# Second attention with stacked heads on row halves, the division inside its loop, and the last two linear layers as one pipeline over token tiles

**Profile.** How to read it: one execution, slowest core, us unless ns; L and a number is a source line. 1 busy time by engine, 2 the same in 40 slices (tenths; PEclk the granted TensorE clock), 3 DMA queues, 4 the chain that set the end, 5 groups by cost and what they waited for, 6 DMA issues and landing times. The chain is left out here.

```text
span 1814.4 us, 22682 instructions
## 1 busy us (share of the span) xinstructions
PE 1600.4 (88%) x8326; PEld 1086.5 (60%) x8326; DVE 1078.5 (59%) x1730; ACT 813.5 (45%) x1470; POOL 181.8 (10%) x156
## 2 busy tenths in 40 slices
PE   6949999999999999694699989694899999999377
PEld 4636677667776676583588878582455555553254
DVE  5836666666666665353534346437788888880465
ACT  5325666665666665220422222210366666668110
POOL 2831211121111110000000000001500000000000
PEclk9969999999999999897799999896699999999588
DMA  3242122111211111443212110458332222300201
GB/s 123 93 156 65 62 75 81 62 62 60 93 63 60 59 46 53 159 128 63 91 68 69 35 47 1 145 197 144 102 49 41 45 42 41 54 7 8 56 0 47
DMA packets 69519, 129.41 MB, mean 71 GB/s; under 512 B 7444, under 2 KB 36885, under 8 KB 67974
## 3 DMA queue, kind: packets, MB, share of 16 engines
q1 hardware_dynamic: 69416, 128.05, 24.9%
HBM read 89.88 MB, written 38.04 MB: 71 GB/s over the span
## 5 line engine op out<-in xcount | busy, mean ns | idle before, releaser
L1635 DVE TENSOR_REDUCE ah_half_max<-ah_ring 128x1 f32<-128x512 f32 x512 | 318.3, 684 | 71.7 <-PE ah_ring L1532 71.7
L958 DVE TENSOR_REDUCE mh_minus_max<-mh_score 128x1 f32<-128x128 f32 (+7 forms) x256 | 193.7, 757 | 197.5 <-PE mh_score L772 197.3
L1611 ACT ACTIVATE ah_probs<-ah_score 128x1024 f32<-128x1024 f32 x256 | 248.9, 1022 | 121.2 <-PE ah_score L1549 121.1
L1532 PE MATMUL ah_ring<-ah_k_stack,ah_q_stack 128*128 128x512 f32 x512 | 209.3, 465 | 23.9 <-DMA ah_q_stack<-rows_scratch 22.2
L882 ACT ACTIVATE mh_probs<-mh_score,mh_minus_max 128x128 f32<-128x128 f32 (+7 forms) x256 | 189.8, 742 | 36.7 <-DVE mh_minus_max L958 34.3
L1532 PEld LDWEIGHTS ah_ring<-ah_k_stack,ah_q_stack 128*128 128x128 f32 x512 | 94.1, 200 | 150.5 <-DVE ah_half_max L1635 112.6
L1549 PE MATMUL ah_score<-ah_q_stack,ah_k_stack 128*128 128x512 f32 x512 | 163.3, 405 | 4.3 <-DMA ah_q_stack<-ah_minus_max 4.3
L768 PE MATMUL mh_score<-kt_hi,mh_q_hi 128*128 128x512 f32 (+3 forms) x384 | 152.5, 397 | 2.3 <-ACT mh_probs L882 2.3
L1563 PE MATMUL ah_mix<-ah_probs,ah_v 128*32 128x512 f32 x1024 | 136.3, 605 | 0.6 <-ACT ah_probs L1611 0.6
L770 PE MATMUL mh_score<-kt_hi,mh_q_lo 128*128 128x512 f32 (+3 forms) x384 | 132.7, 346 | 0.0
L769 PE MATMUL mh_score<-kt_lo,mh_q_hi 128*128 128x512 f32 (+3 forms) x384 | 132.1, 344 | 0.0
(11 more groups left out here) (236 smaller groups left out, 2948.8 us busy)
## 6 DMA issues: line engine op xcount, KB each, us to landing
mh_w<-in_w_pairs SPq DMA_DIRECT2D x16, 896.0 KB, 5.6
x<-in_w_inner SPq DMA_DIRECT2D x14, 768.0 KB, 4.2
pe_scratch<-fr_pe_out SPq DMA_DIRECT2D x4, 2048.0 KB, 6.6
mh_pe<-pe_scratch SPq DMA_DIRECT2D x16, 512.0 KB, 4.0
mh_spread<-inverse_scratch SPq DMA_DIRECT2D x64, 128.0 KB, 2.9
a_scratch<-mh_mixed SPq DMA_DIRECT2D x32, 256.0 KB, 2.3
a_in<-a_scratch SPq DMA_DIRECT2D x8, 1024.0 KB, 5.9
ah_q_stack<-qk_scratch SPq DMA_DIRECT2D x48, 128.0 KB
```

The lines of the kernel that those rows point to most:

```text
L958: nc.vector.reduce_max(minus_max[:, s % 4:s % 4 + 1], score_ps[s % 2][:, base:base + width], AX.X, negate=True).then_inc(max_ready, 1)
L1532: nc.tensor.matmul(ring[place % 3][:], q_stack[a][:, head, t * P:(t + 1) * P], k_stack[a][:, head % 2, half * BANK:(half + 1) * BANK], sta ...
L1611: nc.scalar.activation(probs[:, 2 * (u % 2) + pair, :], score_ps[pair][:].rearrange("p e n -> p (e n)"), ACT.Exp, scale=MHA_SCALE).then_in ...
L1635: nc.vector.reduce_max(half_max[:, g % 2, head, t, half:half + 1], ring[ring_place(g, n) % 3][:], AX.X).then_inc(max_taken, 1)
```

**Timings so far.**

| | before |
|---|---|
| median of 3 runs | 1815.2 us (1813.78 to 1821.69) |
| the profiled execution, its span | 1816.54 us, 1814.4 us |
| mean granted clock | 0.927 of full |
| busy | PE 88%, DVE 59%, ACT 45%, POOL 10% |
| first maximum of the second attention starts | 1246.5 us |
| last maximum ends | 1632.6 us |
| last share copied out (end of the head loop) | 1675.6 us |
| first DMA of `mha_ratios` | 1689.0 us |
| `reduce_max` of 128x512 | 512 of them, 318.3 us busy |
| exponential of 128x1024 | 256 of them, 248.9 us busy |
| output projection matmuls; last layer's | 480 to 533 ns; 405 to 441 ns each |
| VectorE in the norm blocks: moments, aggregate, scale, add | 697, 182, 810, 692 ns |

**Task.**

```python
def attn(x, qkvw, qkvb, ow, ob):                 # third sublayer, 32 heads of 16
    q, k, v = heads(x @ qkvw + qkvb)             # x is [1, 1024, 512]
    scores = einsum('bhqd,bhkd->bhqk', q, k) / sqrt(16)      # no mask
    probs = softmax(scores)
    ctx = einsum('bhqk,bhkd->bhqd', probs, v)
    return merge(ctx) @ ow + ob

def last(x, qweight, scales, zeros, bias):       # fourth sublayer
    w = (qweight - zeros) * scales               # by groups of 32
    return einsum('bsi,oi->bso', x, w) + bias

x = x + layernorm(attn(layernorm(x), ...))
x = x + layernorm(last(layernorm(x), ...))
```

**Modification.**

- The q stack loses the zero rows and the clearing ahead of it. Maxima and scores are matmuls over 48 and 49 rows, on partitions 0 to 63 or 64 to 127 by head.
- Maxima are taken per half of the query rows (32 of them, half a group): the reduction gives the negative directly, VectorE joins the halves of the keys and transposes in blocks of 32, and four DMAs put the rows into the stack. The maxima are 48 ahead of the scores, not a group and more; 36 come before the first score, not 68.
- The shares go from the output tile to an SBUF tile; VectorE inverts the sums, they go through DRAM to be spread over 16 partitions each, and GpSimd multiplies and splits into parts within the loop. `mha_ratios` is gone. GpSimd splits the later weights in four parts, in the first four groups.
- `mha_tail` takes the place of the ratios and of the two norm blocks: per token tile output projection, norm, residual, norm, transposes, last linear layer, norm, residual, with several tiles under way. ScalarE does the scaling of the norms. Bias is one matmul of two rows, not two of one.

The core of the diff:

```diff
...
+    def put(self, sp, g, half, out, out_taken):
+        rows, cols = self.place(g, half)
+        sp.wait_ge(out_taken, NHALF * g + half + 1)
+        wait(sp, self.ready, NHALF * (g - 1) + half + 1)
+        sp.dma_start(self.sums[half][:], out[HD:P:2 * HD, g % 2, cols]).then_inc(self.sums_in[half], 16)
+        for n in range(4):
+            first = rows.start + n * HD
+            sp.dma_start(self.c[first:first + HD, cols], out[2 * HD * n:2 * HD * n + HD, g % 2, cols]).then_inc(self.c_in[half], 16)
...
+    def invert(self, dve, b):
+        g, half = divmod(b, NHALF)
+        dve.wait_ge(self.sums_in[half], 16 * (g + 1))
+        wait(dve, self.inverse_out[half], 16 * g)
+        self.nc.vector.reciprocal(self.inverse[half][:], self.sums[half][:]).then_inc(self.inverse_ready, 1)
...
+    def spread_inverse(self, sp, g, half):
+        rows, cols = self.place(g, half)
+        sp.wait_ge(self.inverse_ready, NHALF * g + half + 1)
+        sp.dma_start(self.inverse_rows[g, half], self.inverse[half][:]).then_inc(self.inverse_out[half], 16)
+        sp.wait_ge(self.inverse_out[half], 16 * (g + 1))
+        wait(sp, self.ready, NHALF * (g - 2) + half + 1)
+        heads = self.inverse_rows[g, half].rearrange("(n t) q -> n (t q)", n=4).unsqueeze(1)
+        sp.dma_start(self.spread[rows, cols], heads.to_broadcast([4, HD, BANK])).then_inc(self.spread_in[half], 16)
...
+    def divide(self, pool, g, half):
+        rows, cols = self.place(g, half)
+        b, k = NHALF * g + half, g // 2
+        pool.wait_ge(self.c_in[half], 64 * (g + 1))
+        pool.wait_ge(self.spread_in[half], 16 * (g + 1))
+        self.nc.gpsimd.tensor_tensor(self.c[rows, cols], self.c[rows, cols], self.spread[rows, cols], ALU.mult
+                                     ).then_inc(self.multiplied, 1)
+        pool.wait_ge(self.multiplied, b + 1)
+        self.nc.gpsimd.tensor_copy(self.hi[rows, k, cols], self.c[rows, cols]).then_inc(self.hi_ready, 1)
+        pool.wait_ge(self.hi_ready, b + 1)
+        self.nc.gpsimd.tensor_tensor(self.lo[rows, k, cols], self.c[rows, cols], self.hi[rows, k, cols].bitcast(F32), ALU.subtract
+                                     ).then_inc(self.ready, 1)
+        pool.wait_ge(self.ready, b + 1)
...
+def mha_heads(nc, io, scratch, later, shares):
...
+        HALF_MAX = 4 * NT
+        NMAX = NHALF * HALF_MAX
+        TOTAL = NMAX * GROUPS
+        PER_UNIT = NMAX // NUNIT
+        LEAD = 4 * PER_UNIT
+        FIRST = HALF_MAX + 4
+        STACK_DMAS = 12
+        q_stack = [sb(f"q_stack{i}", [P, 2, S], F32R) for i in range(DEPTH)]
...
                 for p in range(2):
-                    for kind, stack, parts in ((0, q_stack[a][:, 2 * p:2 * p + 2, :], (0, 0, 1)), (1, k_stack[a][:], (0, 1, 0))):
+                    for kind, stack, parts in ((0, q_stack[a], (0, 0, 1)), (1, k_stack[a], (0, 1, 0))):
                         for n, part in enumerate(parts):
                             sp.dma_start(stack[64 * p + n * HD:64 * p + (n + 1) * HD, :, :].bitcast(F32),
                                          qk_rows[part, kind, g, p]).then_inc(stacks_in[a], 16)
-                    row = 64 * p + MAX_ROW
-                    sp.dma_start(q_stack[a][row:row + 1, 2 * p:2 * p + 2, :].bitcast(F32), rows_01[0:1, 0:2]
-                                 ).then_inc(stacks_in[a], 16)
                 wait(sp, mixed, NUNIT * (g - DEPTH + 1))
                 sp.dma_start(v[a][:], v_rows[:, :, 4 * g * 2 * HD:4 * (g + 1) * 2 * HD]).then_inc(v_in[a], 16)
 
...
+            def put_max(g, half):
+                sp.wait_ge(rows_ready, NHALF * g + half + 1)
+                for head in range(4):
+                    p, c = divmod(head, 2)
+                    row = 64 * p + PARTS
+                    sp.dma_start(q_stack[g % DEPTH][row:row + 1, c, half * BANK:(half + 1) * BANK].bitcast(F32),
+                                 rows[half][4 * head:4 * head + 4, :]).then_inc(rows_in[half], 16)
...
+                shares.spread_inverse(sp, g - 1, 0)
+                shares.put(sp, g - 1, 1, out, out_taken)
+                if DEPTH <= g + 2 < GROUPS:
+                    load(g + 2)
+                put_max(g, 1)
+                shares.spread_inverse(sp, g - 1, 1)
+                if g <= ND:
+                    load_weights(g - 1)
+                if g == ND + 1:
+                    put_bias()
+                shares.put(sp, g, 0, out, out_taken)
                 if g + 1 < GROUPS:
-                    put_max(g + 1)
-                if g + DEPTH < GROUPS:
-                    load(g + DEPTH)
-                store(g)
-            for a in range(2):
-                sp.wait_ge(ctx_out[a], 64 * GROUPS // 2)
+                    put_max(g + 1, 0)
+            shares.spread_inverse(sp, GROUPS - 1, 0)
+            shares.put(sp, GROUPS - 1, 1, out, out_taken)
+            sp.wait_ge(bias_in, 32)
...
+            for g in range(GROUPS):
+                shares.divide(pool, g, 0)
+                if g < ND:
+                    split_weights(g)
+                if g + 1 < GROUPS:
+                    shares.divide(pool, g, 1)
...
+            def maximum(m):
+                g, n = divmod(m, NMAX)
+                t, c, half, p = n // 8, n // 4 % 2, n // 2 % 2, n % 2
                 a = g % DEPTH
-                t, head, half = n // 8, n // 2 % 4, n % 2
-                place = ring_place(g, n)
                 if n == 0:
-                    wait(pe, stacks_in[a], 16 * (STACK_DMAS * (g // DEPTH + 1) + 2))
-                free_place(pe, place - 3)
-                nc.tensor.matmul(ring[place % 3][:], q_stack[a][:, head, t * P:(t + 1) * P],
-                                 k_stack[a][:, head % 2, half * BANK:(half + 1) * BANK], start=True, stop=True
-                                 ).then_inc(max_ready, 1)
-
...
+            def one_maximum(m):
+                wait(pe, max_taken, m - 2)
+                maximum(m).then_inc(max_ready, 1)
+
+            def scores(g, u, c):
                 a = g % DEPTH
                 half, j = divmod(u, NT)
-                if u == 0 and pair == 0:
-                    wait(pe, max_row_in, 32 * (g + 1))
-                wait(pe, probs_ready, 2 * (NUNIT * g + u) + pair - 1)
-                for e in range(2):
-                    last = nc.tensor.matmul(score_ps[pair][:, e, :], k_stack[a][:, e, j * P:(j + 1) * P],
-                                            q_stack[a][:, 2 * pair + e, half * BANK:(half + 1) * BANK], start=True, stop=True)
+                if j == 0 and c == 0:
+                    pe.wait_ge(rows_in[half], 16 * 4 * (g + 1))
+                wait(pe, probs_ready, 2 * (NUNIT * g + u) + c - 1)
+                for p in range(2):
+                    rows = stack_rows(p, PARTS + 1)
+                    last = nc.tensor.matmul(score_ps[c][:, p, :], k_stack[a][rows, c, j * P:(j + 1) * P],
+                                            q_stack[a][rows, c, half * BANK:(half + 1) * BANK], start=True, stop=True)
                 last.then_inc(scores_ready, 1)
...
-                while done[0] < min(upto, NMAX * GROUPS):
-                    g, n = divmod(done[0], NMAX)
-                    maximum(g, n)
-                    if n == LATE - 1 and g:
-                        turn_max(g - 1)
+                while done[0] < min(upto, TOTAL):
+                    one_maximum(done[0])
                     done[0] += 1
 
-            maxima(NMAX + LATE)
+            maxima(FIRST)
             for g in range(GROUPS):
                 for u in range(NUNIT):
-                    ahead = PER_UNIT * (NUNIT * (g + 1) + min(u + AHEAD, u * (NUNIT + AHEAD) // NUNIT + 1 if g == 0 else NUNIT + AHEAD))
+                    n = NUNIT * g + u
+                    upto = min(FIRST + 7 * n, HALF_MAX + LEAD + PER_UNIT * n)
                     scores(g, u, 0)
-                    maxima(ahead + 1)
+                    maxima(upto + 2)
                     scores(g, u, 1)
-                    maxima(ahead + 2)
+                    maxima(upto + 3)
                     if u:
                         mix(g, u - 1)
                     elif g:
                         mix(g - 1, NUNIT - 1)
-                    maxima(ahead + PER_UNIT)
-                    if g == GROUPS - 2 and u == NUNIT - AHEAD:
-                        turn_max(GROUPS - 1)
+                    maxima(upto + 7 if n < 4 else upto + 4)
             mix(GROUPS - 1, NUNIT - 1)
...
-            for i in range(DEPTH):
-                nc.vector.memset(q_stack[i][:].bitcast(F32), 0.0).then_inc(q_clear, 1)
...
-def mha_ratios(nc, io, scratch, c_hi, c_lo):
+            def take_one(m):
+                dve.wait_ge(max_ready, m + 1)
+                nc.vector.reduce_max(minus_half[:, m:m + 1], ring[:, m % 3, :], AX.X, negate=True).then_inc(max_taken, 1)
+
+            def join(b):
+                half = b % NHALF
+                if b < NHALF:
+                    dve.wait_ge(cleared, NHALF)
+                dve.wait_ge(max_taken, HALF_MAX * (b + 1))
```

(175 more changed lines are left out.)

241 lines of the change are left out of this document (110 added, 131 removed).

**Effect.** Run time went down by 4.8%.

| | before | after |
|---|---|---|
| median | 1817.6 us (4 runs, 1813.8 to 1821.7) | 1730.5 us (4 runs, 1724.8 to 1738.5) |
| ratio | | 0.9524, 95% interval 0.9478 to 0.9569 |
| span of the profiled execution | 1814.4 us | 1730.0 us |
| first maximum starts | 1246.5 | 1242.8 |
| first score matmul starts | 1291.8 | 1269.3 |

The two profiled executions differ by 84.4 us. The loop ends 26.6 us earlier. From there to the end 138.8 us became 81.0 us, which is the other 57.8 us.

The account below looks back on a forecast made before the run. With the array's halves overlapping, VectorE's maxima were to bound the loop. From 1815 us, 65 came off for the loop and 41 for the tail, giving some 1708 us, range 1672 to 1755 us.

Parts of the forecast that it names:

- an earlier first maximum: Start: without memsets and zero rows the first maximum comes about 5 us earlier, near 1242 us.
- The halves of the array run side by side: Head loop: matmuls on different row halves overlap, so TensorE needs about 2 us a unit instead of 3.04.
- the kernel without the overlap: Head loop: if the halves do not overlap, the loop saves only about 30 us; total about 1743 us.
- VectorE becomes the limit: Head loop: VectorE, at 2.48 us a unit for four maxima, sets the pace instead of TensorE.
- The sum for the loop: VectorE: 317 us of maxima, about 20 extra work, about 7 low clock; last maximum near 1586 instead of 1632 us.
- the 7 allowed: Head loop: about 7 us of VectorE time lost while the clock is low, at 0.69 in that stretch.
- the feared case: Thin matmuls keep the clock low through the loop: 3.7 us a unit on TensorE, about 1830 us; any slower result 0.07.
- The end of the loop: After the last maximum twelve units remain at about 2.1 us; the loop ends near 1611 instead of 1675.6 us.
- The tail: From the loop's end to the kernel's end: about 98 us instead of 139, saving 41.
- the changeover: Between loop and tail: 13.4 us before the change, and the new kernel keeps a changeover.
- The pipeline: Tail, both linear layers: about 6 us a tile, eight tiles and the fill 70 us, low clock some 15 more.

**Why the prediction was right, and where its steps missed.**

The forecast was 1708 us with a range of 1672 to 1755 us; 1730.5 us were measured. Direction and mechanism held, and two sizes were off in opposite directions.

**The main cause.** The kernel became 87 us faster because two stretches shrank. After the attention loop 138.8 us became 81.0 us: there is no store of the shares to DRAM to wait for, no reading back and no section for the ratios, and the two linear layers run as one pipeline. With the two norm blocks put back one after the other the kernel took 1754.7 us instead of 1730.5, so the pipeline is worth 24 us and the rest of the 57.8 us, some 32 us, is what is gone from between. The loop itself ended 26.6 us earlier. With maxima and scores over all 128 rows again the kernel took 1746.9 us, so the thin matmuls, over 48 and 49 rows, are worth 16 us by the medians. By the profiled executions the 26.6 us are 10.6 from thin matmuls, 12.2 from the new schedule (36 maxima ahead of the first score, not 68, an attribution that no run tests apart) and 3.7 from an earlier first maximum. The forecast put those last at 5 us, for the clearing that is gone; but the first maximum started anywhere from 1241.5 to 1247.9 us in versions that clear nothing, so that reason is not shown.

**The halves of the array run side by side: right.** A maximum and a score on different halves start within 0.01 us, and the unit went from 3.04 to 2.69 us. With maxima and scores over all 128 rows no two started closer than 0.22 us, and the unit was 3.04 us again. This agrees with the Trainium skill, "TensorEngine Tiling (Array Packing)", section "Key Properties", by which different tiles can load weights and multiply in parallel. The forecast priced the kernel without the overlap at 1743 us, and with full rows it took 1746.9; there too two misses cancelled, as its loop ended 13 us earlier than before, not 30, and its tail was shorter than forecast.

**VectorE becomes the limit: nearly right, with its waits 39 us too small.** The sum for the loop took 317 us of maxima, 20 us of extra work and 7 us of low clock, and put the last maximum at 1586 us; it was taken at 1624 us. The maxima measured 318 us, and joins, transposes and reciprocals 1.25 us each time (0.17 + 0.83 + 0.25), 20 us for sixteen. What failed was the waiting. VectorE stood idle for 60.9 us ahead of maxima, 14.5 us of it before the first, so 46.4 us against the 7 allowed, which accounts for the 38 us that the last maximum was late. Of the 46.4 us, 19.8 fell in stretches at full clock and 26.6 at half. There are two sources:

- At full clock each unit leaves 0.22 us. Follow one freed bank of the three that hold products for VectorE: 0.11 us pass until TensorE starts the maximum's matmul that takes it, 0.43 us until the mix behind it starts, 1.0 us until the next maximum's matmul starts and 0.53 us until VectorE can take that, 2.07 us in all; the three banks give VectorE only 3 x 0.62 = 1.86 us of work. Over some 100 units that is 22 us, near the 20 measured at full clock. The forecast took the two engines as independent, and they share three banks and one order. That this chain is the cause is read from the timeline; a version with mixes of one pass does not show it, since its clock was at half throughout the loop.
- The clock. The forecast had the low clock end soon, as before. It lasted 35 us after the first score, and the clock fell to half four times later. With all 128 rows it was full within 8 us of the first score and never fell. So the feared case, thin matmuls at half clock, came true in part: for some stretches and not for the whole loop. The price of that case was under-estimated: it took 3.7 us for a unit at half clock and 1830 us in all, and the units that did run at half clock took 4.16 us. Over 116 units that is 53 us more, some 1880 us, by an estimate from these rows.

**What the waits trigger.** With the loads of later groups left out the kernel took 1720.2 us, with no wait on the rows of the maxima and one fall of the clock instead of several. The loads fill the queues for 10 us and transfers behind them land late. TensorE paused for 1.8 and 1.4 us on such rows (near 1397 and 1494 us), and the clock was then at half for 10 and 7 us. No term of the sum had this. Letting the rows go ahead of the loads is no cure: it took 1755.9 us.

**The end of the loop: right.** Twelve units were to take 25 us after the last maximum; 25.4 us were measured.

**The tail: 17 us too long.** It was put at 98 us and took 81.0. The step that failed is the changeover, carried over at 13.4 us; it took 3.8 us. Before, the copies to DRAM, moving at 18 to 26 GB/s until 1690 us, held the section open, and the change takes them away. The pipeline was put at 85 us and took 77.2. Its clock was 0.91 from the loop's end on, with TensorE busy for 62.9 of 81.0 us; the norm blocks before ran at 0.70 (1700 to 1760 us) and 0.87 (1760 to 1815 us).

**The two misses cancel in part.** 38 us too little for the loop and 17 us too much for the tail leave 21 us, and 1730.5 is 22 us over 1708. That the total came this close is in part luck.

**What to carry to other kernels.**

When a change makes one engine faster, work out the new loop with its buffers and its order, not only with each engine's busy time: add up the path from a freed buffer through everything that the in-order engine does before it fills the next one, and compare it with the work that the buffers hold. Before handing a gap between two sections on as a constant, look what ends it; here 10 of its 13 us were a store that the change removed. With one queue for all transfers, moving a late one ahead of a large load makes the load wait for it and the transfers behind the load later still, and if one of them holds up the limiting engine the loss is larger than the gain (25 us here).

**What the hardware did that was not expected.**

- At the start of the loop, matmuls of 48 rows brought the granted clock up later than matmuls of 128 rows in the same number and order, after the same pause of 5.0 us ahead of the first score. TensorE was marked busy for 9.64 of 10 us (1290 to 1300 us) and the clock was 0.50; with 128 rows it was 1.00 from 1280 us. With thin matmuls and mixes in one pass it was 0.50 to the loop's end, with TensorE busy for 10.00 of 10 us from 1400 to 1410 us.
- In the changed kernel TensorE's pauses of 1.8 and 1.4 us were followed by half clock for 10 and 7 us; its single pauses of up to 0.8 us were not, and nor was one of 1.2 us in the version with the norm blocks put back. The loop with 128 rows had the same loads and no fall, but also no pause of TensorE over 0.4 us after its first score. Whether 128 rows would have kept the clock through a pause of 1.8 us is therefore open.
- VectorE's join, a 128x16 minimum of mostly 0.17 to 0.19 us, took 1.05 us when GpSimd was working on the weights. The timeline of the kernel after:

```profile
1414.08 1.29 POOL L1578 TENSOR_TENSOR ah_raw<-ah_raw,ah_scales 128x512 f32<-128x512 f32 x1
1414.36 1.05 DVE L1693 TENSOR_TENSOR ah_minus_max<-ah_minus_half 128x16 f32<-128x16 f32 x1
```

It ended with GpSimd's instruction, at 1415.4 us. TensorE then paused twice for 0.6 us, waiting for banks, and the clock fell to half near 1418 us; the fall that was left when the loads were taken out has the same join ahead of it, 1.16 us long. A join of 1.09 us in the loop with 128 rows was followed by a pause of 0.4 us and no fall. The trace agrees with the Trainium skill, "SBUF — State Buffer", section "SBUF: two separate sides", by which VectorE and GpSimd share a pair of ports as an exclusive lock, held for a whole instruction.
